# Two graph attention layers: softmax with destinations on partitions, and zero products as stages begin

### Which function is being tuned?

```python
h = (x @ W).reshape(n, H, C)
al_s = jnp.einsum('nhc,hc->nh', h, a_src)
al_d = jnp.einsum('nhc,hc->nh', h, a_dst)
e = jax.nn.leaky_relu(al_s[src] + al_d[dst], NEG_SLOPE)
emax = jax.ops.segment_max(e, dst, num_segments=n)
w = jnp.exp(e - emax[dst])
denom = jax.ops.segment_sum(w, dst, num_segments=n)
alpha = w / denom[dst]
out = jax.ops.segment_sum(h[src] * alpha[:, :, None], dst, num_segments=n)
return out.reshape(n, H * C) + bias
...
h = jax.nn.relu(gat_conv(x, src, dst, W1, a_src1, a_dst1, b1))
h = jax.nn.relu(gat_conv(h, src, dst, W2, a_src2, a_dst2, b2))
return h @ Wfc + bfc
```

### Which lines change?

In `gat` the logits of a head lie with destinations on partitions, in a ring of two heads. VectorE's reduction writes them (`penalty + spread source logit`) while it finds the largest; both exponentials take the destination's terms as bias; VectorE takes the larger; GpSimd multiplies by the counts; TensorE turns the result to sources on partitions through two banks, and ScalarE copies it out of PSUM. The order of the sums and copies runs up to two heads behind the exponentials. VectorE also scales the sums. Head 0's softmax is issued before the last steps of the product. `filler` issues 5 or 6 products of zeros into a free bank at eight places at the start of stages (two in `attention_out`, two in `gat` as it is called twice, one each in `gat_out`, `residual_layer`, `edge_mlp`, `edge_mlp_out`). The tensors `cnt` and `pen` change roles in `gat`, as `counts, penalty = cx.pen, cx.cnt`.

```diff
+def filler(pe, cx, bank, count):
+    for _ in range(count):
+        pe.matmul(cx.ps[:, bank, :], cx.zero_r[:, 0:P], cx.zero_r[:], start=True, stop=True)
...
@@ attention_out, TensorE
         transposes(pe, cx, att, CT, sem["att"], sem["tr"])
+        filler(pe, cx, 4, 6)
         split.tensor(pe, 0, CT, s_mm=sem["wo"])
...
         transposes(pe, cx, z, CT, n1.s_out, sem["tr2"])
+        filler(pe, cx, 4, 5)
         pe.wait_ge(sem["zT"], CT)
...
@@ gat
+    MID = kt + CT - 1 if kt == CT else kt + CT
...
+    @block.gpsimd
+    def _(pool):
+        for i in range(H1 * NT):
+            q, n = i // NT, i % NT
+            pool.wait_ge(sem["m"], i + 1)
+            pool.tensor_tensor(ring[:, q % 2, n, :], ring[:, q % 2, n, :], counts[:, n, :], ALU.mult).then_inc(sem["p"], 1)
...
+        def largest(q, n):
+            dve.wait_ge(sem["asb"], q + 1)
+            if q >= 2:
+                dve.wait_ge(sem["tp"], 2 * (q - 1))
+            dve.tensor_tensor_reduce(out=ring[:, q % 2, n, :], in0=penalty[:, n, :], in1=ps[:, q % 2, :], scale=1.0,
+                                     scalar=-BIG, op0=ALU.add, op1=ALU.max, accum_out=mx[:, n, q:q + 1]
+                                     ).then_inc(sem["mx"], 1)
...
-            dve.scalar_tensor_tensor(out=pm[:, i % 2, :], in0=ex[:, i % 2, 0, :], scalar=1.0,
-                                     in1=ex[:, i % 2, 1, :], op0=ALU.min, op1=ALU.max).then_inc(sem["pm"], 1)
...
-            dve.scalar_tensor_tensor(out=pr[:, q % 2, s, :], in0=pm[:, i % 2, :], scalar=1.0,
-                                     in1=cx.cnt[:, s, :], op0=ALU.min, op1=ALU.mult).then_inc(sem["p"], 1)
+        def numerators(q, n):
+            i = q * NT + n
+            dve.wait_ge(sem["e"], 2 * (i + 1))
+            dve.tensor_tensor(ring[:, q % 2, n, :], ex[:, i % 2, :], ring[:, q % 2, n, :], ALU.max).then_inc(sem["m"], 1)
...
+            dve.reciprocal(rd[:, q, n:n + 1], ps[:, 4 + n, C1:C1 + 1]).then_inc(sem["rd"], 1)
+            dve.wait_ge(sem["rd"], i + 1)
+            dve.tensor_scalar(o[:, n, q * C1:(q + 1) * C1], ps[:, 4 + n, 0:C1], rd[:, q, n:n + 1], None, ALU.mult
+                              ).then_inc(sem["o"], 1)
...
+        for q in range(2, H1):
+            for n in range(NT):
+                largest(q, n)
+            numerators(q, 0)
+            numerators(q, 1)
+            outputs(q - 2, 0)
+            outputs(q - 2, 1)
+            numerators(q, 2)
+            outputs(q - 2, 2)
+            numerators(q, 3)
+            outputs(q - 2, 3)
...
@@ gat, ScalarE
+        def exponentials(q, n):
+            i = q * NT + n
+            act.wait_ge(sem["dd"], 2 * (q + 1))
+            if i >= 2:
+                act.wait_ge(sem["m"], i - 1)
+            act.activation(ex[:, i % 2, :], ring[:, q % 2, n, :], ACT.Exp, bias=dd[:, 0, n, q:q + 1]).then_inc(sem["e"], 1)
+            act.activation(ring[:, q % 2, n, :], ring[:, q % 2, n, :], ACT.Exp, bias=dd[:, 1, n, q:q + 1], scale=0.2
+                           ).then_inc(sem["e"], 1)
+        def turned(q, pair):
+            if q >= 2 and pair == 0:
+                act.wait_ge(sem["agg"], NT * (q - 1))
+            act.wait_ge(sem["tp"], 2 * q + pair + 1)
+            act.activation(pr[:, q % 2, 2 * pair:2 * pair + 2, :], ps[:, 2:4, :], ACT.Copy).then_inc(sem["pr"], 1)
...
+        for n in range(NT):
+            exponentials(2, n)
+        turned(1, 0)
+        turned(1, 1)
+        for n in range(NT):
+            exponentials(3, n)
+        for q in range(2, H1):
+            turned(q, 0)
+            turned(q, 1)
...
@@ gat, TensorE
+        filler(pe, cx, 7, 5)
...
-        split.tensor(pe, 0, 2 * kt, s_mm=sem["mm"])
+        split.tensor(pe, 0, MID, s_mm=sem["mm"])
...
+        def turn(q, pair):
+            pe.wait_ge(sem["p"], NT * (q + 1))
+            if q or pair:
+                pe.wait_ge(sem["pr"], 2 * q + pair)
+            for s in (2 * pair, 2 * pair + 1):
+                for n in range(NT):
+                    m = pe.transpose(ps[:, 2 + s % 2, n * P:(n + 1) * P], ring[:, q % 2, n, s * P:(s + 1) * P],
+                                     cx.ident[:])
+            m.then_inc(sem["tp"], 1)
...
+        spread(0)
+        spread(1)
+        split.tensor(pe, MID, 2 * kt, s_mm=sem["mm"])
         pe.wait_ge(sem["ones"], 1)
+        turn(0, 0)
+        turn(0, 1)
+        sums(0, 0)
+        spread(2)
+        spread(3)
+        sums(0, 1)
+        turn(1, 0)
+        turn(1, 1)
+        sums(1, 0)
+        sums(1, 1)
+        turn(2, 0)
...
```

More of the change, by code:

```diff
@@ L1178, with gat_output, gat @@
 W_ = C1 + 4
-def gat_output(h_mem):
-    return h_mem[:, 0:HT * N].rearrange("p (k n) -> p k n", k=HT)
-def gat(cx, st, tag, W, kt, xT, h_mem, spare, a_src, a_dst, b, s_w, w_count, x_in):
+def gat_output(ring):
+    return ring[:].rearrange("p r n c -> p (r n) c")
+def gat(cx, st, tag, W, kt, xT, h_mem, ring, a_src, a_dst, b, s_w, w_count, x_in):
     nc, io = cx.nc, cx.io
@@ L1192, in gat @@
     h = h_mem[:].rearrange("p (n q c) -> p n q c", n=NT, q=H1)
-    outT = gat_output(h_mem)
-    al_b = spare[:, 0:H1 * N].rearrange("p (q n) -> p q n", q=H1)
+    outT = gat_output(ring)
     o = W.rearrange("p k n -> p (k n)")[:, 0:NT * HID].rearrange("p (n c) -> p n c", n=NT)
+    counts, penalty = cx.pen, cx.cnt
     b_c = cx.sb(tag + "b_c", [P, HT], F32, tmp)
     al = cx.sb(tag + "al", [P, NT, 2, H1], F32, tmp)
-    als2 = cx.sb(tag + "als2", [P, NT, H1], F32, tmp)
     junk_al = cx.sb(tag + "junk_al", [P, 2, C1], F32, tmp)
-    junk = cx.sb(tag + "junk", [P, 2, N], F32, tmp)
+    ex = cx.sb(tag + "ex", [P, 2, N], F32, tmp)
     mx = cx.sb(tag + "mx", [P, NT, H1], F32, tmp)
@@ L1204, in gat @@
     dd = cx.sb(tag + "dd", [P, 2, NT, H1], F32, tmp)
[L1205 to L1209, removed]
+    rd = cx.sb(tag + "rd", [P, H1, NT], F32, tmp)
+    with ExitStack() as first:
+        parts = cx.sb(tag + "parts", [P, 8 * C], F32R, first)
     pr = cx.sb(tag + "pr", [P, 2, NT, N], F32, tmp)
-    a_b = pr[:, 1].rearrange("p (a k) c -> p a (k c)", a=2)
-    rd = cx.sb(tag + "rd", [P, NT * H1], F32, tmp)
+    a_b = cx.sb(tag + "a_b", [P, 2, HID], F32, tmp)
     split = Split(cx, tag + "x", parts[:], [
@@ L1215, in gat @@
         chunks([(xT[:, k, :], W[:, k, half * C:(half + 1) * C]) for k in range(kt)], 4 * half)])
-    names = ("small", "count", "ones", "tr", "xT", "mm", "h", "al", "als2", "asb", "asc", "mx", "z", "emax", "dd", "db",
-             "ex1", "ex2", "pm", "p", "agg", "rd", "o", "tr2", "oT")
+    names = ("small", "count", "ones", "xT", "mm", "h", "al", "asb", "mx", "z", "emax", "dd", "e", "m", "p", "tp", "pr",
+             "agg", "rd", "o", "tr2")
     sem = {n: cx.sem(tag + "_" + n) for n in names}
+    s_oT = [cx.sem(tag + "_oT_act"), cx.sem(tag + "_oT_dve")]
     ps = cx.ps
+    MID = kt + CT - 1 if kt == CT else kt + CT
     block = tmp.enter_context(nc.Block())
@@ L1241, in _ @@
         dve.wait_ge(sem["small"], 48)
[L1243 to L1258, removed]
-                return
-            heads = slice(2 * half, 2 * half + 2)
-            dve.wait_ge(sem["al"], 2 * NT * 2 * (half + 1))
-            dve.tensor_scalar(als2[:, :, heads], al[:, :, 0, heads], 0.2, None, ALU.mult).then_inc(sem["als2"], 1)
@@ L1264, in largest, with logits @@
[L1264 to L1274, removed]
+        def logits(half, n):
+            dve.wait_ge(sem["h"], half * NT + n + 1)
+            for q in (2 * half, 2 * half + 1):
+                for k in range(2):
+                    i = ((half * NT + n) * 2 + q % 2) * 2 + k
+                    if i >= 2:
+                        dve.wait_ge(sem["al"], i - 1)
+                    dve.tensor_tensor_reduce(out=junk_al[:, i % 2, :], in0=h[:, n, q, 0:C1],
+                                             in1=a_b[:, k, q * C1:(q + 1) * C1], scale=1.0, scalar=0.0,
+                                             op0=ALU.mult, op1=ALU.add, accum_out=al[:, n, k, q:q + 1]
+                                             ).then_inc(sem["al"], 1)
@@ new lines, in outputs, with rectified @@
+            dve.wait_ge(sem["rd"], i + 1)
+            dve.tensor_scalar(o[:, n, q * C1:(q + 1) * C1], ps[:, 4 + n, 0:C1], rd[:, q, n:n + 1], None, ALU.mult
+                              ).then_inc(sem["o"], 1)
+        def rectified(c):
+            dve.wait_ge(sem["tr2"], c + 1)
+            dve.tensor_scalar(outT[:, c, :], ps[:, c % 4, :], b_c[:, c:c + 1], 0.0, ALU.add, ALU.max
+                              ).then_inc(s_oT[1], 1)
+        if kt == CT:
+            for n in range(NT):
+                logits(0, n)
+                if n % 2:
+                    split.vector(dve, kt + 2 + n // 2, kt + 3 + n // 2)
+            for n in range(NT):
+                largest(0, n)
+            for n in range(NT):
+                numerators(0, n)
+            for n in range(NT):
+                largest(1, n)
+            for n in range(NT):
+                logits(1, n)
+                numerators(1, n)
+        else:
```

(176 more changed lines are left out.)

24 lines of the change are left out of this document (3 added, 21 removed).

### Where does the old version spend its time?

The page is one execution under the profiler, slowest core; times in us unless marked ns, Lnnn a source line. Parts: engine busy times, 40 slices in busy tenths (PEclk is TensorE's granted clock), DMA queues, the critical chain, the costliest instruction groups (busy, mean ns, idle before and its releaser), DMA issues. The chain is left out here.

```text
span 1160.0 us, 12876 instructions
## 1 busy us (share of the span) xinstructions
PE 965.3 (83%) x4321; PEld 747.6 (64%) x4324; DVE 760.1 (66%) x1473; ACT 628.7 (54%) x820; POOL 436.9 (38%) x360
## 2 busy tenths in 40 slices
PE   2977878899679688798876897789999999999953
PEld 2745366555457577686765676567877887787742
DVE  6575964565356568448856455557787788788656
ACT  2464366111135346544642443588889888889551
POOL 5775777777100000000000000665666666663020
PEclk9988988799879897999898898889999999999986
DMA  6178156966500150000022205788877877783010
GB/s 217 41 267 313 32 180 210 326 195 190 139 1 0 44 211 1 16 22 1 1 97 75 82 1 191 141 165 217 161 137 148 163 148 136 150 162 54 0 28 36
DMA packets 60847, 136.27 MB, mean 117 GB/s; under 512 B 17280, under 2 KB 17280, under 8 KB 58112
## 3 DMA queue, kind: packets, MB, share of 16 engines
q0 software_dynamic: 28320, 52.54, 24.7%
q1 hardware_dynamic: 29840, 77.89, 19.0%
q10 hardware_dynamic: 2640, 5.24, 1.3%
HBM read 105.60 MB, written 30.05 MB: 117 GB/s over the span
## 5 line engine op out<-in xcount | busy, mean ns | idle before, releaser
L1660 POOL DMA_INDIRECT wB<-xa_dram,src_i x64 | 112.5, 1757 | 517.7 <-DMA xa_dram<-xab 430.8
L186 PE MATMUL ps<-parts 128*128 128x512 f32 x792 | 198.5, 412 | 42.1 <-DVE parts L173 40.8
L186 PEld LDWEIGHTS ps<-parts 128*128 128x128 f32 x792 | 157.2, 201 | 82.9 <-DVE parts L173 25.8
L1821 PE MATMUL ps<-oh,m_hl 128*128 128x512 f32 x512 | 124.8, 396 | 1.1 <-DVE m_hl L1735 1.1
L1669 POOL DMA_INDIRECT wB<-xb_dram,dst_i x64 | 105.0, 1640 | 23.5 <-issue 19.2
L1821 PEld LDWEIGHTS ps<-oh,m_hl 128*128 128x128 f32 x512 | 93.9, 188 | 20.6 <-DVE m_hl L1735 2.0
L143 PE MATMUL ps<-W2h,hh 128*128 128x512 f32 x256 | 102.0, 398 | 3.1 <-DVE hl L1724 3.1
L143 PE MATMUL ps<-W2h,hl 128*128 128x512 f32 x256 | 101.3, 396 | 0.0
L143 PE MATMUL ps<-W2l,hh 128*128 128x512 f32 x256 | 101.3, 396 | 0.0
L854 PE MATMUL ps<-xT,local_f 128*128 128x512 f32 x140 | 78.9, 654 | 6.0 <-DVE xT L690 5.7
L605 POOL DMA_INDIRECT s<-s_dram,pair_i x70 | 71.3, 1018 | 30.5 <-issue 21.0
(11 more groups left out here) (350 smaller groups left out, 2053.3 us busy)
## 6 DMA issues: line engine op xcount, KB each, us to landing
ec_dram<-ec SPq DMA_DIRECT2D x16, 1024.0 KB, 4.4
wB<-ec_dram SPq DMA_DIRECT2D x32, 512.0 KB, 6.7
s_dram<-wB SPq DMA_DIRECT2D x4, 2048.0 KB, 7.6
wB<-in_L_gnn_W_dram SPq DMA_DIRECT2D x4, 2048.0 KB, 13.6
wA<-in_L_gnn_W_dram SPq DMA_DIRECT2D x2, 2048.0 KB, 9.9
wB<-in_L_gnn_W_dram SPq DMA_DIRECT2D x1, 4096.0 KB, 14.9
wA<-in_L_gnn_W_dram SPq DMA_DIRECT2D x3, 1024.0 KB, 10.9
wA<-in_L_gnn_Wfc_dram SPq DMA_DIRECT2D x1, 2048.0 KB, 19.7
```

Source lines behind the costliest of these rows:

```text
L186: m = pe.matmul(self.ps[:, bank + n, :], a[:, i % 2, 0, cols], b[:, i % 2, 1, :], start=first and j == 0, stop=last and j == 2)
L1660: pool.indirect_dma_start(g[:, k % G, u, :], None, st["xa_dram"], Offset(ap=cx.src_i[:, B * k + u:B * k + u + 1], axis=0), compute_op=ALU. ...
L1821: m = pe.matmul(ps[:, 4 + c, :], a[:, 1 - r, u, c * P:(c + 1) * P], oh[:, 1 - r, u, :], start=False, stop=False)
```

### How long did it take before?

| what | us |
|---|---|
| median of 3 runs | 1157.42 (1151.81 to 1158.68) |
| profiled execution, its own time | 1162.06 |
| its span | 1160.0 |
| TensorE matmul busy | 965.3 (83%) |
| VectorE busy | 760.1 (66%) |
| ScalarE busy | 628.7 (54%) |
| GpSimd busy | 436.9 (38%) |
| mean granted TensorE clock | 0.921 |

### Did it help?

New time over old: 1.0079, so slower.

| kernel | median us | ratio to before | 95% interval |
|---|---|---|---|
| before | 1157.5 (10 runs) | 1 | |
| with the change | 1166.0 (10 runs) | 1.0079 | 1.0061 to 1.0098 |

What follows compares the result with a forecast made beforehand. The prediction took TensorE to set the order where the change acts. First layer +6, second layer +1 and zeros -14 summed to -7 us, giving 1150 us, range 1134 to 1168 us.

Steps and rivals of the forecast that it cites:

- TensorE's work per head stays near 10 us: Graph layers, per head: three spreads of about 1 us become one, 16 turnings add 1.9 us; TensorE's work stays near 10 us.
- TensorE therefore sets the order: Second graph layer, from 555.0 us on: TensorE hardly pauses, so it sets the order where the change acts.
- GpSimd's product costs about 1.5 us a tile and lags VectorE by one tile: Softmax of the graph layers: GpSimd's product by the counts takes about 1.5 us a tile, one tile behind VectorE.
- the first layer loses 6 us and the second 1 us: First layer: about 20 us of TensorE waiting after the products against some 14, plus 6; second comes out even, plus 1.
- the turnings wait for ScalarE's copies: Per head, turnings with two banks wait for two ScalarE copies, about 1.1 us each, standing behind a later head's exponentials.
- the zeros give 14 us, about 2 us at six or seven places: Stage starts: zeros fill the wait before the first split at six or seven of eight places, 2 us each, minus 14.
- The way to slower that was named: Zeros don't bring the clock forward while the engine ring stalls as counted: 1165 us or more; slower by over 1%: 0.19.

### Why was the prediction wrong?

**The outcome.** The forecast was 7 us faster: 6 us lost in the first layer, 1 us lost in the second, 14 us won by the products of zeros. The kernel became 0.8% slower instead (1157.5 to 1166.0 us), because the new softmax costs 18.5 us where 7 us were counted, and the zeros give back 9.4 us of it and not 14. (These and the next differences are of ratios to the kernel before, times 1157.5 us; each is good to some 3 us either way.) The cost has two separate main causes. First, GpSimd's multiplications by the counts run beside VectorE and hold up its instructions: with the multiplication left out the kernel was 8.9 us faster, and with one of nearly that size that nobody reads or waits for 6.9 us of those 8.9 us were back. Second, the source logits of heads 2 and 3 come late, each behind a maximum of head 1, and head 2's spreads and exponentials wait for them: with them put first (and some of ScalarE's copies moved ahead, which alone gave nothing) the kernel was 5.8 us faster, and 5.7 us faster when GpSimd's multiplications had been left out as well. With both causes taken away it was 14.6 us faster; 3.9 us of the 18.5 us stay without a shown cause.

**That TensorE's work per head stays near 10 us: right. That TensorE therefore sets the order: not in the changed kernel.** The sums of a head take 7.8 us right behind a wait and 3.65 us a pair otherwise, where they took 7.1 us; a spread takes 1 us at full clock, the turnings of a head about 2.1 us. TensorE was busy 48.0 of 60.9 us behind the first layer's product before, and 46.6 of 68.5 us after: a little less work and 9 us more waiting.

**That GpSimd's product costs about 1.5 us a tile and lags VectorE by one tile: the step that failed most.** The duration was right (1.34 us), and so was the lag, which is worth 2.0 us in all, less than the noise. What the sum put at nothing, without a word, is what a busy GpSimd does to VectorE, worth 6.9 us. VectorE's timeline and GpSimd's, at the same place in the changed kernel:

```profile
443.14 0.41 DVE L1268 CUSTOM_DVE_ANT_0 g1junk_al<-h,g1a_b 128x256 f32<-128x256 f32 x1
...
443.48 1.47 DVE L1268 CUSTOM_DVE_ANT_0 g1junk_al<-h,g1a_b 128x256 f32<-128x256 f32 x1
```

```profile
443.29 1.38 POOL L1248 TENSOR_TENSOR ring<-ring,pen 128x512 f32<-128x512 f32 x1 [1.66 <-DVE ring L1297]
```

The instruction that was running when GpSimd began is done in its 0.41 us. The next, of the same size, takes 1.47 us and ends at 444.95 us, 0.28 us after GpSimd's. It looks held until the other has ended, rather than slowed in proportion. This agrees with the Trainium skill, "SBUF — State Buffer", section "SBUF: two separate sides": a VectorE instruction with two inputs in SBUF and a GpSimd instruction that reads SBUF, as this one does, compete for a shared pair of ports, and whichever starts first has it for the whole instruction while the other blocks. The rows also show an instruction that is spared: VectorE's largest logit, with one input in PSUM and one in SBUF, took 681 ns on average in the changed kernel and 683 ns with GpSimd idle, and 0.67 or 0.68 us each of the four times that it ran in a stretch of three products of GpSimd (544.7 to 549.3 us). So the conflict could be read off the diff: 16 products a layer beside logits and maxima whose inputs both lie in SBUF. An estimate of VectorE's own loss, from the means with and without the product: in each layer 32 logits at 0.10 us more and 16 maxima at 0.23 us more (0.19 us in the second), about 13 us in all, of which 6.9 us reach the kernel's time.

**That the first layer loses 6 us and the second 1 us: the direction was right, the size was not (9.9 and 7.4 us in the traces).** The forecast followed the copies that stand behind exponentials and counted 20 us of TensorE's waiting behind the first layer's product, where some 14 had been. By the traces TensorE was idle there for 22.0 us (8.4 of them waiting for GpSimd, 12.0 for the copies), against 12.9 us before: 9 us more, not 6; its busy time fell by 1.4 us. Another 2.3 us were lost ahead of that, as the last part of the product took 12.6 us from the first features on instead of 10.3. In the second layer the forecast let the product lose 5 us and the rest win 4 us; the product lost 8.4 us and the rest won 1.1 us. The clock has a share in both layers: it was 0.54 of full in the 13 us after the first of the waits, and the mean behind the first layer's product fell from 0.89 to 0.83. In the second layer two spreads took 3.78 us after a wait of 5.84 us, and 2.05 us where TensorE had been busy. So a long wait costs more than its own length.

**That the turnings wait for ScalarE's copies: right in the trace, but those waits do not pace the layer.** The step that is missing in the forecast is the row of VectorE's instructions, in which the logits of heads 2 and 3 stand behind head 1's maxima. With some of the copies moved ahead, the first layer's wait of 6.3 us for a copy became one of 1.2 us, a wait of 4.1 us for the logits took its place, and the time did not fall (1169.1 us). With the logits of heads 2 and 3 put first as well it fell to 1161.0 us. Nor is an interruption of the product lost time: with head 0's softmax of the second layer moved behind the product, the product was 6.8 us shorter and the layer no shorter.

**That the zeros give 14 us, about 2 us at six or seven places: right in mechanism, a term one and a half times too large.** Alone they gave 9.4 us (0.9919, interval 0.9898 to 0.9941). In the changed kernel's trace the starts of stages moved by 4.7 us in the attention output (two places with zeros), by 2.9 us in the second layer and by 0.7 us in the first, readings that are good to 2 or 3 us; in the residual and the edge stage the wait for the first step stayed as it was (4.55 and 4.63 us, 4.45 and 4.36 us), where the zeros themselves still ran at the lower clock (five took 2.47 us, against 1.39 us in the second layer) and ended 4.6 and 1.0 us before the product began.

**The way to slower that was named** (1165 us, the zeros without effect while the stalls of the softmax are as counted) has the right time by luck: the zeros worked, and the new softmax cost 18.5 us, 2.6 times what was counted.

### What carries over to other kernels?

Before work is given to GpSimd because it is idle, look at which VectorE instructions will run beside it: those with both inputs in SBUF were held here for the rest of GpSimd's instruction (0.41 us became 1.47 us), so the price is theirs and not only GpSimd's own. The longest wait in a trace names the last releaser, not the chain that paces the loop; ask what else the next step needs and when that is ready, and put first the work that a later head's whole chain hangs on. And judge a change that is made of two parts one part at a time: here one part gains 0.8% and the other loses 1.6%.

### What did the runs show of the hardware?

- A VectorE instruction of 0.41 us with both inputs in SBUF took 1.47 us when it came after the start of a GpSimd product of 1.38 us; VectorE's mean over 32 of them went from 418 to 515 ns. Those with one input in PSUM and one in SBUF did not change (683 and 681 ns).
- One instruction with a single input did the same: VectorE's `ex <- rcount`, 128x512 in SBUF, took 0.41 us before and 1.12 us in the changed kernel, where it began 0.44 us after a product of GpSimd had begun and ended 0.29 us after it. The Trainium skill ("SBUF — State Buffer", same section) counts VectorE's two-port modes among those that take the shared pair; whether this one runs in such a mode no row shows.
- Five products of zeros, 1.4 us of TensorE's time, shortened the wait for the second layer's first step from 5.34 to 2.87 us in one kernel and to 4.30 us in another. The granted clock in the stretch behind them was 1.00 in the first and 0.65 in the second.
